# A two-layer decoder on one core: six stages in blocks of their own, or one block with interleaved stages

### Which function is being tuned?

```
x = _layernorm(x + _L0_attn_ref(x, ...))               # random-feature linear attention, 16 heads
x = _layernorm(x + _L0_xattn_ref(x, ctx, ctx, ...))    # softmax cross attention
x = _layernorm(x + _L0_ffn_ref(x, ...))                # gated: 128 -> 512 -> 512 -> 512 -> 128
x = _layernorm(x + _L1_attn_ref(x, ...))               # causal attention on sines and cosines of x
x = _layernorm(x + _L1_xattn_ref(ctx, x, ctx, ...))    # softmax cross attention
x = _layernorm(x + _L1_ffn_ref(x, ...))                # 8 experts, 2 for each token, limited capacity
```

```
k_probs, k_idx = jax.lax.top_k(probs, K)
rank = jnp.take_along_axis(jnp.cumsum(onehot, axis=0) - 1, flat_e[:, None], axis=1)[:, 0]
keep = rank < capacity
buf = jnp.zeros((E, capacity, H), x.dtype).at[flat_e, slot].add(dispatched)
h = jax.nn.silu(jnp.einsum('ech,ehf->ecf', buf, w1))
out_buf = jnp.einsum('ecf,efh->ech', h, w2)
```

### Which lines change?

All six stages become one block. Each stage is now made of five generators, one for each engine, that yield at every step; `merged` lays down one order of steps for all engines, and each engine's program follows it. Where a stage used to wait for a barrier, its first steps wait for the semaphore of the one ahead that frees a bank or a buffer, or that says that a tile is normed. The tokens stay in one tensor in SBUF (`xs`), which every stage reads and overwrites, so the stores and loads between stages are gone. SBUF is given out from the left and from the right in turn. The feed-forward loses its hardware loop and a part of its buffers, the void slots for the experts are written during the first stage, the routing has eight groups of four tiles in place of five groups, and the expert weights are loaded and split during L1x.

```
-        self.ctx.close()
-        self.nc.clear_and_free_semaphores(self.sems)
-        self.nc.all_engine_barrier()
+class Core:
+    def __init__(self, nc):
...
+        self.xs = sb("xs", [P, NB, 2, P + 2])
...
+    def x(self, n):
+        return self.xs[:, n, 0, 0:P]
...
-    GROUPS = ((0, 8), (8, 8), (16, 8), (24, 4), (28, 4))
+    GROUPS = tuple((4 * k, 4) for k in range(8))
...
+class AfterSoftmax:
+    def tiles_free(self, eng):
+        eng.wait_ge(self.a["normed"], NB)
+
+    def normed(self, eng, n):
+        eng.wait_ge(self.x["normed"], n + 1)
...
+    def hidden_free(self, pe, m):
+        if m == 1:
+            pe.wait_ge(self.x["pv"], NB)
...
```

In softmax_attention, the norm and the first transpose:

```
         def norm(o):
             act.wait_ge(s_nm, o + 1)
-            if rt:
-                out = rt.xs[:, o, 0, 0:P]
-            else:
-                since(act, stored[o % 4], 16 * (o // 4))
-                out = y_t[:, o % 4, :]
-            act.activation(out, p_y[:, 0:P], ACT.Identity, scale=rstd[:, o % 2, :],
+            act.activation(x(o), p_y[:, 0:P], ACT.Identity, scale=rstd[:, o % 2, :],
                            bias=nmr[:, o % 2, :]).then_inc(s_ln, 1)
...
         def turned(a):
-            pe.wait_ge(xl[a % 8], 16 * (a // 8 + 1))
+            before.normed(pe, a - lo)
+            if a == lo:
+                before.pj_free(pe)
...
-            pe.transpose(p_pj[:, 0:P], x_t[:, a % 8, :], idn[:, :]).then_inc(s_tr, 1)
+            pe.transpose(p_pj[:, 0:P], x(a), idn[:, :]).then_inc(s_tr, 1)
```

In feed_forward, the weight splits, one for each step:

```
+        for k in range(SPLITS):
...
+            high(dve, tops[k], raw[k]).then_inc(s_wh, 1)
...
+        for k in range(SPLITS):
+            pool.wait_ge(s_wh, k + 1)
+            low(pool, rests[k], raw[k], tops[k]).then_inc(s_wl, 1)
+            yield
```

In mixture, on ScalarE and GpSimd, one expert for each step:

```
+        for e in range(E):
+            act.copy(w1_h[:, e, :].bitcast(F32R), w1_s[:, e, :]).then_inc(s_wh, 1)
+            yield
...
+        for e in range(E):
+            pool.wait_ge(s_wh, e + 1)
+            low(pool, w1_l[:, e, :], w1_s[:, e, :], w1_h[:, e, :]).then_inc(s_wl, 1)
+            yield
```

The order of the steps:

```
+def merged(stages):
+    l0a, l0x, l0f, l1a, l1x, l1f = range(6)
+    left = [s.steps for s in stages]
+    order = []
+    def take(k, count=1):
+        order.extend([k] * count)
+        left[k] -= count
+    take(l0a, 1 + 6)
+    take(l0x, 1)
+    take(l0a, 2)
+    take(l0x, 1)
+    take(l0a, left[l0a] - 5)
+    for n in range(5):
+        take(l0a)
+        take(l0x)
+    take(l0x, 2)
+    take(l0f, 1)
+    take(l0x, 4)
+    for n in range(10):
+        take(l0x)
+        take(l0f)
+    take(l0x, left[l0x] - 5)
+    take(l0f)
+    for n in range(5):
+        take(l0x)
+        take(l0f, 2)
+    take(l0f, 3 + 13)
+    take(l1a)
+    take(l0f, 13)
+    take(l1a)
+    take(l0f, 13 * (NC - 4))
+    for n in range(3):
+        take(l0f, 2)
+        take(l1a)
+    take(l0f, 7)
+    take(l1a)
+    take(l0f)
+    take(l1a)
+    take(l0f)
+    take(l1a, 8)
+    take(l1x)
+    take(l1a, 4)
+    take(l1x)
+    take(l1a, left[l1a] - 5)
+    for n in range(5):
+        take(l1a)
+        take(l1x)
+    take(l1x, 3)
+    take(l1f)
+    for e in range(8):
+        take(l1x)
+        take(l1f)
+    take(l1x, left[l1x])
+    take(l1f, left[l1f])
+    return order
+
+def follow(order, programs):
+    for k in order:
+        next(programs[k])
...
+        @block.tensor
+        def _(pe):
+            follow(order, [s.tensor(pe) for s in stages])
```

More of the change, by code:

```diff
@@ L1 @@
+import itertools
 from contextlib import ExitStack
@@ L17 @@
 EPS_LN = 1e-5
[L20 to L77, removed]
 def high(eng, out, whole):
@@ L746, in trig_attention, with row_scores @@
-def trig_attention(nc, name, banks, x_in, x_out, w_rep, b_qk, quarter, wv, wo, ident, pair_rows, causal):
+                    mm = pe.matmul(bank_of("keys", t, g)[:, j * P:(j + 1) * P], sel[rows, j, :], nmT[rows, t % 2, :],
+                                   start=False, stop=True, skip_group_check=True)
+                    if j == 3:
+                        mm.then_inc(s_st, 1)
+        def row_scores(m, groups):
+            if groups[0] == 0:
+                pe.wait_ge(s_qm, m + 1)
+                pe.wait_ge(s_k, m + 1)
+            for g in groups:
+                bank_free(pe, "rows", m, g)
+            for j in range(4):
+                for g in groups:
+                    rows = slice(32 * g, 32 * g + 32)
+                    q_hi = qm[rows, m % 4, j, :].bitcast(BF16)[:, 1:2 * P:2]
+                    k_hi = kT[rows, m % 4, :].bitcast(BF16)[:, 1:2 * P:2]
+                    mm = pe.matmul(bank_of("rows", m, g)[:, j * P:(j + 1) * P], q_hi, k_hi, start=True, stop=True,
+                                   skip_group_check=True)
+                    if j == 3:
+                        mm.then_inc(s_sq, 1)
@@ new lines, in output @@
+        def output(o):
+            pe.wait_ge(s_oT, o + 1)
+            pe.wait_ge(s_xb, o + 1)
+            since(pe, s_ln, o)
+            if o == lo:
+                before.y_free(pe)
+            pe.matmul(p_y[:, 0:P], oT[:, o % 2, :], wo_s, start=True, stop=False)
+            pe.matmul(p_y[:, 0:P], idn[:, :], xb[:, o % 2, :], start=False, stop=True).then_inc(s_y, 1)
+        for t in STEPS:
+            a, m, w, v, o = t + 3, t + 2, t + 1, t - 1, t - 3
+            if live(t):
+                scores(t)
+            if rt and t == lo + 2:
+                pe.wait_ge(rt.consts, 80)
+                pe.wait_ge(rt.ready, rt.n_ready)
+            if rt and t >= lo + 4:
+                routed(t - lo)
+            if live(o):
+                output(o)
+            if live(a):
+                turned(a)
+            if a == lo:
+                pe.wait_ge(consts, n_consts)
+                pe.wait_ge(blank, 3)
+                pe.wait_ge(ready, 2)
+                if biased:
+                    before.ring_free(pe, 0)
+                    pe.matmul(pool5[0][:, 0:P], bv_w[:, :], wo_s, start=True, stop=True).then_inc(s_bw, 1)
+            if a == lo + 1:
+                pe.wait_ge(ready, n_ready)
+            if live(m):
+                row_scores(m, (0, 1))
+            if live(a):
+                pe.wait_ge(s_xc, a + 1)
+            if live(w):
+                max_turned(w)
+            if live(a):
+                project(a)
+            if live(m):
+                row_scores(m, (2, 3))
+            if live(v):
+                weighted(v)
+            yield
@@ L755, in trig_attention @@
+    return Stage(tiles, (sync, gpsimd, tensor, scalar, vector), 2 + len(STEPS), lo=lo, normed=s_ln, mc=s_mc, v=s_v, ring=s_ex,
+                 pv=s_pt, pj=s_pj)
+def trig_attention(core, name, side, banks, before, w_rep, b_qk, quarter, wv, wo, pair_rows, causal, first):
     LUT = 512
@@ new lines, in trig_attention, with live, x, sync @@
+    n_consts, n_ready = 16 * 7, 6
+    STEPS = range(lo - 7, lo + NB + 5)
+    def live(n):
+        return lo <= n < lo + NB
+    def x(n):
+        return core.x(n - lo)
+    def sync(sp):
+        before.tiles_free(sp)
+        sp.dma_start(w_s[:, :], w_rep.partition_broadcast(P)).then_inc(consts, 16)
+        for dst, src in ((b_s, b_qk), (quar, quarter), (tri, causal), (pmask, pair_rows), (wv_s, wv), (wo_s, wo)):
+            sp.dma_start(dst[:, :], src).then_inc(consts, 16)
+        yield
+        yield
+        for t in STEPS:
+            yield
@@ new lines, in scalar, with copy_x, exps, sines @@
+    def scalar(act):
+        yield
+        yield
+        act.wait_ge(blank, 1)
+        def copy_x(w):
+            act.wait_ge(s_tr, w + 1)
+            since(act, s_pj, w - 1)
+            act.copy(xT[:, w % 2, :], p_pj[:, 0:P]).then_inc(s_xc, 1)
+        def exps(t, r):
+            act.wait_ge(s_st, t + 1)
+            act.activation(probs[:, t % 2, 4 * r:4 * r + 4, :], p_st[r][:, :], ACT.Exp,
+                           scale=float(2 * DK) ** -0.5).then_inc(s_ex, 1)
+        def sines(n):
+            act.wait_ge(s_an, 4 * n + 4)
+            since(act, s_st, 4 * (n - 1))
+            since(act, s_qm, 4 * (n - 1))
+            at = 4 * (n % 2)
+            act.activation(sn[:, at:at + 4, :, :].rearrange("p n f q -> p (n f q)"),
+                           an[:, at:at + 4, :].rearrange("p n q -> p (n q)"), ACT.Sin, scale=STEP,
+                           bias=mpi[:, :]).then_inc(s_sn, 1)
+        def norm(o):
+            act.wait_ge(s_nm, o + 1)
+            act.activation(x(o), p_y[:, 0:P], ACT.Identity, scale=rstd[:, o % 2, :],
+                           bias=nmr[:, o % 2, :]).then_inc(s_ln, 1)
+        for t in STEPS:
+            if live(t - 4):
+                norm(t - 4)
+            if live(t + 2):
+                copy_x(t + 2)
+            if live(t):
+                since(act, s_pv, t - 1)
+                for r in range(4):
+                    exps(t, r)
+            if t % 4 == 0 and live(t + 4):
+                sines(t // 4 + 1)
+            yield
@@ L1680, in mixture @@
-def mixture(nc, name, banks, x_out, routing):
+    tiles = Tiles(core, name, side)
```

(194 more changed lines are left out.)

2803 lines of the change are left out of this document (1293 added, 1510 removed).

### What does the profiler show before the change?

The page is one execution under the profiler, slowest core; times in us unless marked ns, Lnnn a source line. Parts: engine busy times, 40 slices in busy tenths (PEclk is TensorE's granted clock), DMA queues, the critical chain, the costliest instruction groups (busy, mean ns, idle before and its releaser), DMA issues. The chain is left out here.

```text
span 1358.8 us, 32432 instructions
## 1 busy us (share of the span) xinstructions
PE 1081.7 (80%) x12018; PEld 837.0 (62%) x12049; DVE 685.1 (50%) x1907; ACT 629.9 (46%) x1466; POOL 578.9 (43%) x1115
## 2 busy tenths in 40 slices
PE   6999579999459999999368887769987830899965
PEld 5888456666348888888245555446655520799952
DVE  2777447777464445444355554437788750121203
ACT  3666336767323333333046666426665610544413
POOL 1444415455430000000256665424457876556643
PEclk9999859999869999999679899959999965899988
DMA  1111111111118200100100000012311110432224
GB/s 47 34 33 34 35 30 37 41 38 32 51 68 259 66 23 25 34 25 16 51 1 21 25 25 15 17 51 95 101 38 55 42 32 19 67 62 50 50 88 125
DMA packets 87702, 66.57 MB, mean 49 GB/s; under 512 B 11434, under 2 KB 81477, under 8 KB 86052
## 3 DMA queue, kind: packets, MB, share of 16 engines
q1 hardware_dynamic: 80100, 56.67, 14.8%
q0 software_dynamic: 4864, 6.08, 1.6%
q10 hardware_dynamic: 2592, 1.85, 0.5%
HBM read 36.23 MB, written 29.84 MB: 49 GB/s over the span
## 5 line engine op out<-in xcount | busy, mean ns | idle before, releaser
L1765 POOL DMA_INDIRECT pairs<-L1f_yo,L1f_xg x88 | 87.9, 998 | 62.4 <-DVE L1f_yo L1890 37.4
L1510 POOL TENSOR_TENSOR L0f_vare<-L0f_mv,L0f_eps 128x4 f32<-128x4 f32 x8 | 2.2, 279 | 251.5 <-DVE L0f_mv L1654 251.5
L695 DVE TENSOR_REDUCE L0x_nmax<-bank 128x4 bf16<-128x512 f32 x128 | 81.6, 679 | 50.1 <-PE bank L409 50.1
L94 PE MATMUL bank<-L0f_a_high,L0f_h_high 128*128 128x512 f32 x256 | 102.6, 401 | 3.3 <-DVE L0f_a_low L87 3.2
L695 DVE TENSOR_REDUCE L1x_nmax<-bank 128x4 bf16<-128x512 f32 x128 | 81.9, 681 | 44.1 <-PE bank L409 44.1
L94 PE MATMUL bank<-L0f_a_high,L0f_h_low 128*128 128x512 f32 x256 | 101.0, 395 | 0.0
L94 PE MATMUL bank<-L0f_a_low,L0f_h_high 128*128 128x512 f32 x256 | 101.0, 395 | 0.0
L550 ACT ACTIVATE L1x_probs<-bank 128x512 f32<-128x512 f32 x128 | 73.0, 602 | 23.1 <-PE bank L393 23.1
L550 ACT ACTIVATE L0x_probs<-bank 128x512 f32<-128x512 f32 x128 | 73.0, 603 | 20.7 <-PE bank L393 20.7
L1813 PEld LDWEIGHTS bank<-L1r_w,L1f_hid 128*120 128x120 f32 x704 | 80.0, 183 | 1.0
L1813 PE MATMUL bank<-L1r_w,L1f_hid 128*120 128x128 f32 x704 | 80.6, 272 | 0.0
(11 more groups left out here) (325 smaller groups left out, 3047.1 us busy)
## 6 DMA issues: line engine op xcount, KB each, us to landing
slots<-L0f_void SPq DMA_DIRECT2D x4, 1340.6 KB, 17.0
L1f_xg<-slots SPq DMA_DIRECT2D x8, 670.3 KB, 9.1
pairs<-L0f_zero SPq DMA_DIRECT2D x4, 1024.0 KB, 18.5
L1r_w<-in_e SPq DMA_DIRECT2D x2, 2048.0 KB, 8.9
L1f_ab<-pairs SPq DMA_DIRECT2D x16, 256.0 KB, 4.0
L0a_x<-in_x SPq DMA_DIRECT2D x32, 64.0 KB, 2.2
between<-L0a_y SPq DMA_DIRECT2D x32, 64.0 KB, 1.5
L0x_x<-between SPq DMA_DIRECT2D x32, 64.0 KB, 1.8
```

Source lines behind the costliest of these rows:

```text
L94: mm = pe.matmul(out, w.bitcast(F32R), x.bitcast(F32R), start=start and k == 0, stop=stop and k == 2)
L695: dve.tensor_reduce(nmax[:, m % 2, 32 * g:32 * g + 4], bank_of("rows", m, g).rearrange("p (h k) -> p h k", k=P), AX_X, ALU.max, negate=Tru ...
L1765: pool.indirect_dma_start(parts[3], bass.IndirectOffsetOnAxis(ap=at, axis=0), yo[0:TS, e % 2, t, :], None, bounds_check=TOP_K * NB * P - 1 ...
```

### What were the times without the change?

| | |
|---|---|
| median of 3 runs | 1362.4 us (1358.13 to 1363.32) |
| profiled execution | 1360.7 us, its span 1358.8 us |
| granted TensorE clock, mean | 0.904 |
| busy TensorE / VectorE / ScalarE / GpSimd | 1081.7 / 685.1 / 629.9 / 578.9 us |
| read from and written to DRAM | 36.23 MB and 29.84 MB |

### What was expected?

TensorE was taken to bound most stages, with troughs at the borders. The gain was 126 us at four borders, plus 20 at the fifth, minus 10 and 12: 124 us, or 1238 us, between 1203 and 1280.

### What happened to the run time?

Change in run time: -6.9%.

The changed kernel takes 1270.2 us (median of 4 runs, 1257.68 to 1273.15) against 1362.2 us before (median of 4 runs, 1358.13 to 1363.32). The ratio is 0.931, with a 95% interval of 0.9277 to 0.9343: 92 us less. The profiled execution took 1273.15 us, with a span of 1271.1 us and a mean granted clock of 0.934.

A forecast was written before the change was run, and what follows sets the result against it.

The forecast's parts named there:

- the cause: Removing barriers, DRAM trips and each stage's fill and drain, all on the critical path, returns nearly all of 126 us.
- The trips through DRAM: Between stages: stores and loads on the path that sets the end, removed with barriers, fill and drain; no size of their own.
- The troughs at the first four borders: TensorE lacks 6, 9, 8 and 4 tenths of 34 us slices, about 92 us; with 34 us of clock, 126 us.
- The slices of the second softmax attention: TensorE's busy slices in both softmax attentions were said to read 8 to 9, as a sign that it bounds them.
- half of the time that matmuls spend at half clock would return: At the first four borders, matmuls in troughs run at half clock; full clock returns half of such time, some 34 us.
- Give-back inside the stages: Loss of 10 us for eight routing groups' small VectorE chains and 12 us where splits and two stages share in-order engines.
- The fifth border: Before the experts, not overlappable: about 20 scatters left in place of 30 give 13 us, the earlier weight split some 7.
- The rival that the pauses were paying for the clock: Behind the first border, clock falls a tenth over 900 us and steps stall: about 1375 us; chance of slower 0.04.

### Why was the prediction right on the outcome, and where its sum was off?

The prediction was a time of 1238 us, between 1203 and 1280 us, and very likely faster. The kernel takes 1270.2 us, ratio 0.931 (0.9277 to 0.9343). The direction was right, and so was the cause in the main; the gain was 92 us, where the sum had 124 us. Most terms of the sum erred to the same side, so a wide range and not a cancelling of errors kept the time inside it.

In what follows, a stage's tiles are dated by the start of the layer norm's mean and variance, which each tile has once. A gap runs from the last tile of one stage to the first of the next.

**The cause.** The kernel is faster because each stage's first steps and weight splits now run beside the last steps of the stage ahead, and because no barrier keeps an engine from running on. With the stages strictly in turn in one block it took 1319.6 us, so the interleaving is worth 49.4 us. With a block and a barrier for each stage besides, and the tokens still resident in SBUF, it took 1358.9 us, the time of the kernel before (ratio 0.9988, 0.9968 to 1.0008). So the blocks and barriers are worth another 39 us in this kernel, 16 us of it since the expert weights no longer wait for a barrier, which the kernel before avoided by loading them early, during the second softmax attention.

**The trips through DRAM, named as a cost beside the barriers and the fill and drain.** Without them, but with the barriers, the time stayed as it was. The four gaps ahead of the experts' were then 11.5 us shorter than before, with other losses against it. The barriers had 22 us of these four gaps and the interleaving 71 us. Whether any of the 11.5 us belongs to the trips is open.

**The troughs at the first four borders, forecast at 92 us of idle TensorE and 34 us of clock.** The four gaps fell from 223.4 to 119.0 us, by 104 us in place of 126 us. The fall was 37 us at the second border, 26 us at the third and 22 us at the fourth, where the same reading of slices and of matmuls at half clock gives 36, 33 and 25 us. At the first border it gives 33 us, and the gap fell by 19 us. The slices of the second softmax attention don't all read 8 to 9 before, as was said: one reads 7. The sum doesn't hang on it.

**The step that failed: half of the time that matmuls spend at half clock would return, 34 us.** In the stretches at half clock around the four borders the matmuls took 69.6 us before and 54.3 us after, so by the same rule 8 us returned. At the second, third and fourth border together they took 44.3 us before and 24.9 us after, so that a part of the clock came back there. At the first border they took more than before, 29.5 us where it was 25.3 us. And the second softmax attention has some 20 us of matmuls at half clock between 883 and 1014 us, where the kernel before had the full clock. Over the whole span, read in windows of 1 us, matmuls took 104 us at half clock before and 99 us after. The mean granted clock rose from 0.904 to 0.934 all the same, because the idle time at half clock shrank.

At the first border the clock fell in both kernels, to 1.2 GHz: at 159 us for 41 us before, at 157 us for 34 us after. In the changed kernel a pause stood ahead of it, in the linear attention's last steps, where TensorE has no further tile to project and waits for VectorE:

```profile
154.61 0.64 PE L1172 MATMUL bank<-L0a_e,L0a_kvm 128*32 128x128 f32 x16
157.04 0.79 PE L1181 MATMUL bank<-L0a_w,L0a_oT 128*128 128x128 f32 x2 [1.79 <-DVE L0a_oT L1293]
```

Which wait brings the clock down is not settled. With five routing groups put back, a kernel whose first border is the same, the same wait of 1.79 us stood there and the matmuls behind it ran at full clock. The clock fell some 6 us later, behind a second wait:

```profile
157.84 0.49 PE L1181 MATMUL bank<-L0a_w,L0a_oT 128*128 128x128 f32 x2 [1.79 <-DVE L0a_oT L1293]
...
162.91 0.46 PE L1181 MATMUL bank<-L0a_w,L0a_oT 128*128 128x128 f32 x2 [1.32 <-ACT C_xs L1243]
```

The Trainium skill, TensorE: Matmul & The Clock Gate, in its section on HAM oscillation, says of a kernel with short bursts of matmuls that the waits for DMA between them bring the clock down, so that the next burst starts slow. The trace agrees with the fall, from 1.00 to 0.50 around such waits, which are here for VectorE and ScalarE.

The filled trough then ran slow: 29.5 us of matmuls in the 34 us to 191 us. Filling the trough with work didn't raise the clock in it here. What that cost is seen in how soon the first tile of the softmax attention comes behind the 25th tile of the linear attention:

- 34 us at half clock, in the changed kernel: 62.7 us.
- 24 us at half clock, with the same order at this border and five routing groups: 59.0 us.
- 6.8 us at half clock, with 28 extra matmuls to bridge the waits, which take 4.6 us of TensorE: 56.0 us.
- No half clock, with the softmax attention's step put ahead of the linear attention's in five pairs: 49.4 us, 13.2 us sooner than in the changed kernel.

The first two lines differ at this border in the clock and not in the program: 10 us less of half clock brought the tile 3.7 us sooner. At that rate, as an estimate, 34 us cost some 12 us, which is most of the 14 us that the first border fell short of its forecast. The swap also starts the softmax attention a step earlier, and what part of the 13.2 us that has is not measured. With 92 extra matmuls the clock stayed up but nothing was gained, as they took 15 us themselves. The kernel with the pairs swapped took 1262.2 us, ratio 0.9279 (0.9251 to 0.9306), which overlaps the changed kernel's.

**Give-back inside the stages, forecast at 10 us for the routing and 12 us for shared engines.** The stages grew by 30 us from first to last tile. The second softmax attention grew by 10.9 us; with five routing groups put back it took 182.1 us against 181.8 us before, so its growth goes with the eight groups and their chains of small VectorE instructions, and that estimate was right in size. With the stages in turn the same eight groups cost only 6.2 us there, so a part of it comes with the interleaving. The linear attention and the first softmax attention grew by 9.0 and 8.1 us, and with the stages in turn by 1.0 us and nothing, so this is the price of interleaving their last tiles, and the 12 us were too few. It is hardly the clock's: with the pairs swapped, and no half clock at the border, the two grew by 8.6 and 8.2 us.

**The fifth border, forecast at 13 us for fewer scatters and 7 us for the split moved ahead.** The smaller groups left 22 scatters in place of 30, and this saves 9.9 us (204.5 us in place of 214.4 us from the last tile to the experts' first). That is what the groups cost in the stage, so the regrouping is worth nothing in sum: with five groups the kernel took 1264.7 us, ratio 0.928 (0.9241 to 0.932). The experts started 4.9 us sooner behind the last scatter, because the load of their tokens no longer waits for a barrier: it is issued 2.2 us behind the start of the last scatter, where it was 7.2 us. The weight split didn't earn that by being moved: with the stages in turn, where it comes behind the scatters, the gap is 203.9 us.

The rival that the pauses were paying for the clock is not borne out: over the whole span, matmuls took no more time at half clock than before (99 and 104 us).

### What carries over to other kernels?

Idle time at a border can be forecast from the slices, but it comes back with a discount: here the gaps gave 119 us and the stages took 30 us of it, 11 us for the routing's groups and most of the rest for interleaved last tiles. Don't count on all of the clock to return because a trough is filled: it came back in part at three borders and not at the first. Look at which engine's steps run dry first, as the order of two stages' steps can matter as much as the overlap. From the first tile of the linear attention to the first tile of the softmax attention it took 172.2 us with the stages in turn, 167.2 us interleaved, and 157.3 us with the pairs of steps swapped. When a regrouping shortens a tail, price what each further group costs in the loop; here the two cancelled to within 1 us.

### What did the runs show of the hardware?

At half clock TensorE can look fully used and stay slow. In the changed kernel the row below is busy for 3.40 of 3.40 us at 0.50, and the clock came back 17 us later. So a full busy row doesn't tell that TensorE is fast.

```profile
170.80:174.20 3.40, 3.40 (x20) 2.67 (x20) 2.31 (x6) 0.27 (x1) 1.16 (x5) 0.50 0.00 0
```

The Trainium skill, Trainium Kernel Development and Optimization, in its section on performance expectations, calls the busy time of matmuls a bad metric for how close a kernel is to its limit, because they are pipelined. The trace agrees that it misleads, here by the clock: with the pairs swapped and at 1.00, TensorE was busy for 15.4 us between 160 and 180 us and started 232 matmuls, against 16.7 us and 132 in the changed kernel at 0.50.

The same program didn't always lose the clock alike. The four runs of the changed kernel had mean clocks of 0.934, 0.935, 0.940 and 0.950 with spans of 1271.1, 1267.9, 1268.3 and 1255.8 us. The profiled run with the pairs swapped lost the clock for 6.8 us from 50 us on, in steps that the changed kernel has in the same order and ran at full clock. So a single profile of such a border is one draw. Why a run keeps the clock was not tried.
